# Codes transposed in two-byte words and stored in fours, activations in natural order, rounding moved to GpSimd, and six buffers for the down product's input

### What is the reference?

```python
def _act_quant(x):
    scale = 127.0 / jnp.clip(jnp.max(jnp.abs(x), axis=-1, keepdims=True), 1e-05)
    return jnp.clip(jnp.round(x * scale), -128.0, 127.0) / scale
def _weight_quant(w):
    scale = 1.0 / jnp.clip(jnp.mean(jnp.abs(w)), 1e-05)
    return jnp.clip(jnp.round(w * scale), -1.0, 1.0) / scale
def _bitlinear(x, w):
    return jnp.einsum('bsi,oi->bso', _act_quant(x), _weight_quant(w))

# x: 8 x 2048 x 1024; 16 heads of 64; INNER = 4096
xn = layernorm(x)
# attention with ALiBi bias and causal mask, w_in 1024 x 3072, w_out 1024 x 1024
attn = softmax(q @ k.T / 8 + alibi) @ v @ w_out + b_out
gate = silu(_bitlinear(xn, w_gate)); up = _bitlinear(xn, w_up)   # 4096 x 1024 each
ffn = _bitlinear(gate * up, w_down)                              # 1024 x 4096
y = x + attn + ffn
```

### What does the change do?

- The codes of the weights are transposed in two-byte words (32x32 blocks of bf16) instead of four-byte words. Four chunks are interleaved in one buffer of 128x2048 and stored with one DMA; there are two such buffers where there were four of 128x512. The rows of a chunk are picked so that the stored array has runs of 256 bytes where it had 128. The matmuls read the codes with a step of two bytes instead of four.
- The activations are written in natural order, so that one instruction subtracts the rounding constant where there were two with strided operands. In the first stage this instruction moves from VectorE to GpSimd, behind the cast of a later tile, with two buffers nq.
- n2T has four more buffers, in the room of the gate codes, used from the seventh down product on.
- The sum of absolute values is written over its own input instead of a scrap buffer.

```diff
+def n2T_at(s):
+
+    return s % 2 if s < 6 else (s - 4) % 6
-        self.s_mg = d("s_mg", [INNER, D // 4], I32).ap()      (s_mu, s_md too)
+        self.s_mg = d("s_mg", [INNER // 4, D * 2], BF16).ap() (s_mu, s_md too)
...
-        self.wqm = [b(WS + 512 * i, 512) for i in range(4)]
-        self.junk = b(WS + 2048, 1024)
+        self.wqm = [b(WS + 2048 * i, 2048) for i in range(2)]
-        self.nq = b(PB + 128, 1024)
+        self.nq = [b(PB + 128 + 1024 * i, 1024) for i in range(2)]
-        self.n2T = [b(OU + 4096 * i, 4096) for i in range(2)]
+        self.n2T = [b(OU + 4096 * i, 4096) for i in range(2)] + [b(X + 4096 * i, 4096) for i in range(4)]
...
     def sync(self, e):
...
+                if s == 5:
+                    for ahead in (6, 7, 8):
+                        self.sp_n2T(e, ahead)
+                elif s > 5 and s + 3 < NT:
+                    self.sp_n2T(e, s + 3)
...
     def sp_codes(self, e, upto):
-        for done in range(self.stored, upto):
-            w, c = divmod(done, 32)
-            e.wait_ge(self.dve["dve_code"], done + 1)
-            e.dma_start(out=self.wdst[w][c],
-                        in_=self.wqm[done % 4].bitcast(I32)).then_inc(self.d["d_code%d" % (done % 4)], 16)
+        for g in range(self.stored // 4, upto // 4):
+            w, c = divmod(g, 8)
+            e.wait_ge(self.dve["dve_code"], 4 * g + 4)
+            e.dma_start(out=self.wdst[w][c], in_=self.wqm[g % 2]).then_inc(self.d["d_code%d" % (g % 2)], 16)
...
+    def sp_n2T(self, e, s):
+        at = n2T_at(s)
+        e.wait_ge(self.d["d_n2s0"], 16 * (s + 1))
+        e.wait_ge(self.d["d_n2s1"], 16 * (s + 1))
+        if 2 <= s < 6:
+            e.wait_ge(self.pe["pe_down"], 2 * (s - 1))
+        elif 6 <= s < 10:
+            e.wait_ge(self.pe["pe_gate"], 8 * NT)
+        elif s >= 10:
+            e.wait_ge(self.pe["pe_down"], 2 * (s - 5))
...
     def sp_wT(self, e, codes, stored, q, sem):
-        e.dma_start(out=codes.bitcast(I32)[32 * q:32 * q + 32, :].rearrange("i (c g k) -> i c g k", c=2, k=32),
-                    in_=stored.rearrange("(g i) (c q k) -> q i c g k", i=32, q=4, k=32)[q]).then_inc(self.d[sem], 16)
+        e.dma_start(out=codes[32 * q:32 * q + 32, :].rearrange("i (c g r) -> i c g r", c=4, r=128),
+                    in_=stored.rearrange("(g i) (c q r) -> q i c g r", i=32, q=4, r=128)[q]).then_inc(self.d[sem], 16)
...
     def tensor(self, e):
-        mg = self.mg.bitcast(F8).rearrange("p (c t o) -> p c o t", c=2, o=4)
-        nT = [tile.rearrange("p (c h t l) -> p c h l t", c=2, h=2, l=2) for tile in self.nT]
+        mg = self.mg.bitcast(F8).rearrange("p (c t o) -> p c o t", c=4, o=2)
+        nT = [tile.rearrange("p (c t o) -> p c o t", c=4, o=2) for tile in self.nT]
...
     def act_abs(self, e, w, r):
-        e.activation(out=self.junk, in_=self.wqb[n % NB], func=AF.Abs,
+        e.activation(out=self.wqb[n % NB], in_=self.wqb[n % NB], func=AF.Abs,
...
     def vector(self, e):
             if i >= 2:
                 t = i - 2
-                e.wait_ge(self.act["act_y"], t + 1)
-                if t >= 1:
-                    e.wait_ge(self.dve["dve_nb"], t)
-                for h in range(2):
-                    own.inc(e.tensor_scalar(out=self.nq.rearrange("t (c h p l) -> t h c p l", c=2, h=2, l=2)[:, h],
-                                            in0=self.xt[t % 4].rearrange("t (c p h l) -> t h c p l", c=2, h=2, l=2)[:, h],
-                                            scalar1=MAGIC, scalar2=None, op0=ALU.subtract))
-                own.settled(e)
+                e.wait_ge(self.gp["gp_nq"], t + 1)
...
-                e.transpose(out=self.nb[t % 2].bitcast(I32), in_=self.nq.bitcast(I32)).then_inc(self.dve["dve_nb"], 1)
+                e.transpose(out=self.nb[t % 2].bitcast(I32), in_=self.nq[t % 2].bitcast(I32)).then_inc(self.dve["dve_nb"], 1)
...
     def dve_quant(self, e, t):
-            for h in range(2):
-                own.inc(e.tensor_scalar(out=self.nq2.rearrange("t (c h p l) -> t h c p l", c=4, h=2, l=2)[:, h],
-                                        in0=hs[:, 2048 * hf:2048 * hf + 2048].rearrange("t (c p h l) -> t h c p l", c=4, h=2, l=2)[:, h],
-                                        scalar1=MAGIC, scalar2=None, op0=ALU.subtract))
+            own.inc(e.tensor_scalar(out=self.nq2, in0=hs[:, 2048 * hf:2048 * hf + 2048], scalar1=MAGIC, scalar2=None,
+                                    op0=ALU.subtract))
...
     def dve_code(self, e, w, c):
-        if done >= 4:
-            e.wait_ge(self.d["d_code%d" % (done % 4)], 16 * (done // 4))
-        e.transpose(out=self.wqm[done % 4].bitcast(I32), in_=self.cq.bitcast(I32)).then_inc(self.dve["dve_code"], 1)
+        g, m = divmod(done, 4)
+        if g >= 2:
+            e.wait_ge(self.d["d_code%d" % (g % 2)], 16 * (g // 2))
+        e.transpose(out=self.wqm[g % 2].rearrange("p (j m k) -> p m j k", m=4, k=32)[:, m],
+                    in_=self.cq.rearrange("p (j k) -> p j k", k=32)).then_inc(self.dve["dve_code"], 1)
...
     def gpsimd(self, e):
-        for i in range(NT):
+        for i in range(NT + 2):
             if i < NT:
                 e.wait_ge(self.act["act_xn"], i + 1)
                 if i >= 2:
                     e.wait_ge(self.pe["pe_xT"], i - 1)
                 e.tensor_copy(out=self.xb[i % 2], in_=self.xn[i % 2]).then_inc(self.gp["gp_xb"], 1)
+            if i >= 2:
+                t = i - 2
+                e.wait_ge(self.act["act_y"], t + 1)
+                if t >= 2:
+                    e.wait_ge(self.dve["dve_nb"], t - 1)
+                e.tensor_scalar(out=self.nq[t % 2], in0=self.xt[t % 4], scalar1=MAGIC, scalar2=None,
+                                op0=ALU.subtract).then_inc(self.gp["gp_nq"], 1)
```

More of the change, by code:

```diff
@@ L281, in __init__ @@
         self.s_acc = d("s_acc", [L, D], F32).ap()
-        self.s_mg = d("s_mg", [INNER, D // 4], I32).ap()
-        self.s_mu = d("s_mu", [INNER, D // 4], I32).ap()
-        self.s_md = d("s_md", [INNER, D // 4], I32).ap()
+        self.s_mg = d("s_mg", [INNER // 4, D * 2], BF16).ap()
+        self.s_mu = d("s_mu", [INNER // 4, D * 2], BF16).ap()
+        self.s_md = d("s_md", [INNER // 4, D * 2], BF16).ap()
         self.s_n2 = d("s_n2", [L, INNER // 2], I32).ap()
@@ L290, in __init__ @@
         self.c_id = nc.inline_tensor(id_np, name="c_id")
-        self.wsrc = [self.w_gate.rearrange("(t p) f -> t p f", p=128),
-                     self.w_up.rearrange("(t p) f -> t p f", p=128),
-                     self.w_down.rearrange("(t p) (s f) -> s t p f", p=128, s=4)]
+        self.wsrc = [self.w_gate.rearrange("(t b m k) f -> t m b k f", b=4, m=4, k=32),
+                     self.w_up.rearrange("(t b m k) f -> t m b k f", b=4, m=4, k=32),
+                     self.w_down.rearrange("(t b m k) (s f) -> s t m b k f", b=4, m=4, k=32, s=4)]
         self.wdst = [w.rearrange("(t p) f -> t p f", p=128) for w in (self.s_mg, self.s_mu, self.s_md)]
@@ L332, in memory @@
         self.ones_row = b(o + 384, 128, 1)
-        self.bv_row = b(o + 512, 1024, 1)
-        self.bo_row = b(o + 1536, 1024, 1)
-        A = (o + 2560 + 15) // 16 * 16
+        self.bo_row = b(o + 512, 1024, 1)
+        A = (o + 1536 + 15) // 16 * 16
         X = A + 16384
@@ L347, in memory @@
         self.wqb = [f(WB + 2048 * i, 1024) for i in range(NB)]
-        self.wqm = [b(WS + 512 * i, 512) for i in range(4)]
-        self.junk = b(WS + 2048, 1024)
-        self.cq = b(WS + 3072, 512)
+        self.wqm = [b(WS + 2048 * i, 2048) for i in range(2)]
+        self.cq = b(WS + 4096, 512)
+        self.bv_row = b(WS, 1024, 1)
         self.wv = b(A, 8192)
@@ L391, in signals @@
         self.d = sems("d_const d_bqk d_bias d_wv d_wo d_wqk0 d_wqk1 d_x0 d_x1 d_x2 d_x3 d_id d_n0 d_n1 "
-                      "d_w0 d_w1 d_w2 d_w3 d_w4 d_w5 d_code0 d_code1 d_code2 d_code3 d_sums0 d_sums1 d_rec d_rbc d_mgT d_muT d_mdT "
-                      "d_acc0 d_acc1 d_acc2 d_acc3 d_nT0 d_nT1 d_nT2 d_nT3 d_n2s0 d_n2s1 d_n2T0 d_n2T1 "
+                      "d_w0 d_w1 d_w2 d_w3 d_w4 d_w5 d_code0 d_code1 d_sums0 d_sums1 d_rec d_rbc d_mgT d_muT d_mdT "
+                      "d_acc0 d_acc1 d_acc2 d_acc3 d_nT0 d_nT1 d_nT2 d_nT3 d_n2s0 d_n2s1 d_n2T0 d_n2T1 d_n2T2 d_n2T3 d_n2T4 d_n2T5 "
                       "d_res0 d_res1 d_y0 d_y1")
@@ L398, in signals @@
                         "dve_wsum dve_wrec dve_wsv dve_code dve_out dve_dq dve_h dve_n2b dve_y")
-        self.gp = sems("gp_xb")
+        self.gp = sems("gp_xb gp_nq")
     def chunk_read(self, e, n):
@@ L439, in sync @@
             elif self.loaded == N_ATTN:
-                self.sp_codes(e, min(64, self.stored + 2))
+                self.sp_codes(e, min(64, self.stored + 4))
             self.sp_wT(e, self.mg, self.s_mg, q, "d_mgT")
@@ L469, in sync @@
                 self.sp_codes_stored(e, 64 + 8 * (k + 1))
-                mdv = self.s_md.rearrange("(s g i) (c q k) -> s q i c g k", s=4, i=32, q=4, k=32)
```

(51 more changed lines are left out.)

### What did one profiled run look like?

How to read it: one execution, slowest core, us unless ns; L and a number is a source line. 1 busy time by engine, 2 the same in 40 slices (tenths; PEclk the granted TensorE clock), 3 DMA queues, 4 the chain that set the end, 5 groups by cost and what they waited for, 6 DMA issues and landing times.

```text
span 1380.4 us, 19536 instructions; the slowest of 8 cores (1361.2 to 1380.4 us)
## 1 busy us (share of the span) xinstructions
PE 1210.6 (88%) x5265; PEld 485.4 (35%) x5304; DVE 793.8 (58%) x1423; ACT 529.6 (38%) x957; POOL 120.5 (9%) x171
## 2 busy tenths in 40 slices
PE   2879787777878887799999999999998999999996
PEld 1333232222322222233444344444443444344342
DVE  6884443675676888321266588888874534511121
ACT  3665798658676666611455211122110011000000
POOL 3211010121111011000000000000000000000000
PEclk9999898989988987799999999999999999999998
DMA  9467895867786678979666437476449134487783
GB/s 184 118 171 159 214 231 148 230 174 200 222 210 216 187 198 187 137 158 207 250 190 188 141 119 174 133 178 120 133 96 196 45 91 107 107 183 170 168 196 77
DMA packets 349001, 228.22 MB, mean 165 GB/s; under 512 B 290144, under 2 KB 304864, under 8 KB 348896
## 3 DMA queue, kind: packets, MB, share of 16 engines
q1 hardware_dynamic: 315696, 176.35, 52.1%
q0 software_dynamic: 30896, 42.23, 13.7%
q10 hardware_dynamic: 2304, 8.39, 1.8%
HBM read 184.72 MB, written 50.46 MB: 170 GB/s over the span
## 4 chain that ended last, share of the span: by engine, by line
PE 62%; DVE 13%; DMA 9%; issue 8%; ACT 5%; SPq 2%; DVEq 1%; POOL 0%; ACTq 0%; POOLq 0%
PE pb L605 30%; PE pb L623 15%; PE pb L681 5%; DMA ar<-s_rec 4%; PE pb L584 4%; ACT ar L805 3%; PE pb L713 3%; PE pb L697 3%; DMA s_rec<-ar 2%; DVE ar L1030 2%; DVE ar L1032 1%; DMA ar<-s_n 1%; PE pb L552 1%; SPq L483 1%; DVE ar L912 1%
## 5 line engine op out<-in xcount | busy, mean ns | idle before, releaser
L605 PE MATMUL pb<-ar 128*128 128x512 fp8e4 x2048 | 462.9, 387 | 0.9 <-DVE ar L876 0.9
L805 ACT ACTIVATE ar<-pb,ar 128x512 bf16<-128x512 f32 (+3 forms) x522 | 264.5, 606 | 128.7 <-PE pb L697 127.9
L605 PEld LDWEIGHTS pb<-ar 128*128 128x128 bf16 x2048 | 196.4, 96 | 265.9 <-issue 1.6
L623 PE MATMUL pb<-ar 128*128 128x512 fp8e4 x1024 | 233.5, 388 | 12.5 <-DMA ar<-s_n 9.6
L780 ACT ACTIVATE ar<-pb,ar 128x512 f32<-128x512 f32 x128 | 88.0, 688 | 377.4 <-PE pb L605 375.5
L681 PE MATMUL pb<-ar 128*128 128x512 bf16 x487 | 140.0, 415 | 45.0 <-DVE ar L1057 20.1
L954 DVE SCALAR_TENSOR_TENSOR ar<-pb,ar 128x512 f32<-128x512 f32 x128 | 94.2, 741 | 129.9 <-PE pb L605 129.2
L713 PE MATMUL pb<-ar 128*65 128x512 bf16 (+3 forms) x502 | 145.1, 374 | 26.0 <-DVE ar L1048 19.1
L623 PEld LDWEIGHTS pb<-ar 128*128 128x128 bf16 x1024 | 98.3, 96 | 147.2 <-issue 17.8
L697 PE MATMUL pb<-ar 64*128 64x512 bf16 (+3 forms) x502 | 118.4, 371 | 21.4 <-ACT ar L805 16.7
L792 ACT ACTIVATE ar<-ar 128x1024 bf16<-128x1024 f32 x96 | 103.2, 1075 | 1.9 <-DMA ar<-w_down 1.9
(11 more groups left out here) (85 smaller groups left out, 765.8 us busy)
## 6 DMA issues: line engine op xcount, KB each, us to landing
ar<-w_gate SPq DMA_DIRECT2D x64, 512.0 KB, 5.4
ar<-w_up SPq DMA_DIRECT2D x64, 512.0 KB, 5.2
ar<-w_down SPq DMA_DIRECT2D x64, 512.0 KB, 5.9
ar<-x SPq DMA_DIRECT2D x32, 512.0 KB, 5.1
s_n<-ar POOLq DMA_DIRECT2D x32, 512.0 KB, 6.0
ar<-s_n SPq DMA_DIRECT2D x64, 256.0 KB, 7.5
ar<-s_rec POOLq DMA_DIRECT2D x32, 256.0 KB, 6.9
s_acc<-ar ACTq DMA_DIRECT2D x16, 512.0 KB, 7.6
```

The lines of the kernel that those rows point to most:

```text
L605: ins = e.matmul(self.P[g % 6][:], nT[t % 4][:, c // 4, c % 4 // 2, c % 2], codes[:, c // 4, c % 4, 512 * oc:512 * oc + 512], start=(c == ...
L623: ins = e.matmul(self.P[6 + half][:], n2T[s % 2][:, c // 4, c % 4 // 2, c % 2], md[:, c // 4, c % 4, 512 * half:512 * half + 512], start=( ...
L805: ins = e.activation(out=self.p_sb[loc][at["ring"]][:, q0 - 512 * j:q1 - 512 * j], in_=self.P[at["bank"]][0:128, q0 - st["wlo"]:q1 - st["w ...
```

### How fast was the old version?

| quantity | value |
|---|---|
| time, median of 3 runs | 1390.15 us (1382.96 to 1392.01) |
| profiled execution, its own time | 1381.99 us |
| its span, slowest core | 1380.4 us (cores 1361.2 to 1380.4) |
| busy: TensorE / VectorE / ScalarE / GpSimd | 88% / 58% / 38% / 9% |
| L605, the gate and up matmuls | 462.9 us busy, 2048 of them |
| L623, the down matmuls | 233.5 us busy, 12.5 us idle before them |
| DMA packets | 349001, of which 290144 under 512 B |

### What did the forecast say?

VectorE was taken to pace normalization, and TensorE to be nearly always busy with feed-forward matmuls from 657 us. From 1383 us: plus 58 normalization, plus 5 and minus 3 attention, minus 5 feed-forward gave 1438 us, range 1408 to 1460.

### Did it help?

Slower: a run takes 32.6% more time than it did.

The changed kernel takes 1837.6 us (median of 4 runs, 1834.71 to 1843.59) where the kernel before took 1391.08 us on the same chips. The ratio is 1.326, with a 95% interval of 1.321 to 1.331; medians here are over all runs, and ratios leave out those in which the cores of one die ran longer at a lower clock (1 of the 4 before, 2 of 10 in one experiment). The forecast was 1438 us.

What follows compares the result with a forecast made beforehand.

Steps and rivals of the forecast that it cites:

- The step that failed: Attention: fewer packets and the wait of L1037 for stores (7.0 us in all) were to give minus 3 us.
- Normalization: First stage: rstd, ScalarE, GpSimd's cast and nq, and the transpose become one serial loop, 11.5 us a tile, not 6.7; plus 58.
- GpSimd's pass: Normalization loop: making nq on GpSimd after its cast, taken as another such pass of about 1.1 us.
- dearer transposes of the codes: Attention: transposing 512 two-byte elements may cost 712 against 445 ns on 64 chunks, part of it on the chain; plus 5 us.
- fewer packets and shorter waits: Attention: fewer packets and L1037's wait for stores, 7.0 us in all; minus 3 us.
- the four more buffers for the down product's input and the larger runs of the w_down codes' load: Feed-forward: TensorE waits 9.6 us for the down product's input; extra buffers and larger md load runs save about 5.
- no gain from reading the codes in two-byte steps: Feed-forward matmuls: 225 ns with four-byte steps, plain bf16 ones no less, so two-byte steps gain nothing.
- The way to the other side: Attention wins back as much from fewer packets and another rhythm, ending near 1380 us; chances 0.05 faster, 0.05 within 1%.

### Why was the prediction wrong, and where it was right?

**The main cause was not in it.** The change also reads each chunk of weights from a new source: four groups of 32 rows, a shape of 4 x 32 x 1024, where it was 128 x 1024. The prediction has no word on it; of the DMA it said only that fewer packets, larger runs and a shorter wait for stores would help. In fact each 512 KB load ran on 4 of the 16 DMA engines. An issue held the sync queue 4.8 us instead of 0.42, ScalarE and VectorE waited 357 and 118 us for chunks, and attention, which waits for their codes, went from 448 to 764 us. Put alone into the kernel before, this access pattern made 1761.5 us of 1380.5 (one run). In the changed kernel, the same rows loaded by four DMAs of 32 rows each took 1468.5 us instead of 1837.6. That is 369 of the 447 us.

**The step that failed** is the one which costed the loads: 3 us were taken off in attention for larger and fewer packets, and the loads of the weights themselves stood in no term. Their size and packets were indeed unchanged. The trace before gives the measure of what 4 engines can carry. A load is 128 packets of 4096 bytes, with a median of 159 ns each; on 4 engines 32 of them stand behind one another, by estimate 5.1 us a load, where a stage with nearly 128 loads in 448 us has 3.5 us for each. Measured were 4.9 us from one issue to the next.

**Normalization: right in mechanism, too small by 24 us.** It was forecast that moving the subtraction to GpSimd, behind a cast that waits for the rstd of a later tile, would close a loop over three engines, and cost 58 us. It cost 82: the stage ends at 212.3 instead of 130.7 us. The loop was as described. The term that was mis-sized is GpSimd's pass, put at 1.1 us after the cast of the same size and measured at 2.77; 13 tiles x 1.7 us make 22 of the missing 24. VectorE does the same pass in 0.69 us. The order alone was at fault, though: with the loads in four DMAs and the same slow pass one place earlier in GpSimd's loop, the stage took 128.9 us and the kernel 1382.5.

**Attention apart from the loads: too small.** Plus 5 us for dearer transposes of the codes and minus 3 for fewer packets and shorter waits were forecast; measured was plus 15.5, with each load cut into four DMAs and the subtraction back on VectorE. A transpose of 512 two-byte elements takes 711 ns, as forecast, against 445 for 256 words. On the 64 chunks of attention that is 17 us of VectorE, and the forecast took less than a third of it for the chain. In that kernel VectorE was busy 15.9 us longer in the stage, TensorE waited 15.1 us longer for VectorE, and no engine waited for a weight load, which speaks against the four issues for each load as the cost. The transposes were not put back alone, so that they are the 15.5 us is read from the trace and not shown by a run.

**Feed-forward: the sign right, the reason wrong.** Minus 5 us was forecast, from the four more buffers for the down product's input and the larger runs of the w_down codes' load, and no gain from reading the codes in two-byte steps, as bf16 matmuls without any step were taken to be no faster. With the loads in four DMAs and the subtraction on VectorE it was minus 23 (minus 14 on the slowest core). Two-byte steps do make a matmul faster, 216 against 225 ns, 28 us in all; the bf16 matmuls of the output projection end each group of 8 with a bias row, and so come to 239 ns each on the whole (2.15 us for 9), but within a group their starts lie 216 ns apart in the trace before. The gain could have been read there. The six buffers gained nothing in TensorE's waits: 9.6 us of waiting for the down product's input and 2.7 for VectorE became 5.2 and 16.5 us, where VectorE waited for the residual behind the early fetches.

**The way to the other side**, that attention would win back the 60 us from fewer packets, didn't come about. VectorE's waits for the loads from s_rec were there as before, with the weight loads in four DMAs and the subtraction on VectorE (46.3 us against 45.2). The granted clock in attention did fall with the slow loads, to 0.72 from 0.87, and was 0.87 again in that kernel.

With both faults mended the time is 0.24% or 0.33% above that of the kernel before (the subtraction ahead of the cast on GpSimd, or on VectorE): matmuls faster by 4% and codes dearer to make come near to cancelling, and neither was measured alone.

### What carries over to other kernels?

Before a DMA gets a new access pattern, look at the size of its outermost dimension on both sides, not only at the bytes and the runs: 4 x 32 x 1024 and 128 x 1024 move the same packets, and an issue of the first held the queue 4.8 us where one of the second held it 0.42. Long issues on a queue, back to back, beside a DMA share far from full (0.41 in attention, where it had been 0.79), are what that looks like in a profile. When a step moves to another engine, write down what stands ahead of it in that engine's order and what that waits for; here the loop closed that way cost 82 us, with a step of 2.77 us on 16 tiles.

### What did the runs show of the hardware?

- A DMA of 512 KB from a source of 4 x 32 rows ends with 4 completion packets, one of 128 rows with 16, and one of 32 rows with 16 as well (7329, 10785 and 18849 in the traces). Four engines moved 107 GB/s while loads stood back to back, with 4096-byte packets of 170 ns on the mean.
- GpSimd's subtraction of a constant from 128x1024 f32 to bf16 took 2.77 us, its cast of the same tile 1.04 us. The Trainium skill ("GPSIMD Engine Reference", section "Engine selection") has operations with one input at roughly line rate. VectorE took 0.69 us for the same subtraction, so here GpSimd took four times as long with one input, and the measurement decides.
- Moving fp8 operands with a step of two bytes ran at 216 ns per 128x512 matmul, with a step of four bytes at 225 ns, both at a granted clock of 1.00.
- A transpose on VectorE of 128x512 two-byte elements took 711 ns, one of 128x256 four-byte words, which is as many bytes, 445 ns.
